# Causal mask of the second sequence: added by TensorE instead of VectorE

## What was changed

The matmul form of the mask is used in both sequences; the VectorE branch is no longer reached.

```diff
             diag = j >= TT * ci
-            pe_mask = diag and s == 0
+            pe_mask = diag
             P.op("tensor", lambda e, j=j, bA=bA, off=off, pm=pe_mask: e.matmul(
                 bA[0:128, off:TC], latd[0:64, 128 * j:128 * j + 128],
                 qp[0:64, off:TC], start=True, stop=not pm,
```

## What the kernel has to compute

```python
latent = einsum('btc,rc->btr', hidden_states, basis_w)
head_mats = core_sym[None] / H + (head_residual - head_residual.mean(0))
lt = einsum('btr,hrs->bhts', latent, head_mats)
att = einsum('bhts,bus->bhtu', lt, latent) / sqrt(R)
att = where(causal, att, -inf)
att = softmax(att, axis=-1)
y = (att @ v) @ o_w.T + o_b
x = layernorm(x + y)
x = layernorm(x + ffn(x))        # sign(w) * alpha weights, exact gelu
```

## Where the time went without the edit

| | before |
|---|---|
| time, median of 2 runs | 3615.64 us (3612.4 to 3618.87) |
| time of the profiled execution | 3616.51 us |
| its span, slowest core | 3614.7 us |
| TensorE matmul busy | 2279.2 us (63%) |
| VectorE busy | 1097.2 us (30%) |
| ScalarE busy | 1134.0 us (31%) |
| mean granted TensorE clock, this core | 0.779 |
| chain that ended last, by engine | PE 47%, DMA 22%, DVE 13%, ACT 10% |

### Its profile

How to read it: one execution, slowest core, us unless ns; L and a number is a source line. 1 busy time by engine, 2 the same in 40 slices (tenths; PEclk the granted TensorE clock), 3 DMA queues, 4 the chain that set the end, 5 groups by cost and what they waited for, 6 DMA issues and landing times.

```text
span 3614.7 us, 37056 instructions; the slowest of 8 cores (3581.6 to 3614.7 us)
## 1 busy us (share of the span) xinstructions
PE 2279.2 (63%) x12954; PEld 1245.1 (34%) x12954; DVE 1097.2 (30%) x1706; ACT 1134.0 (31%) x1647; POOL 92.5 (3%) x158
## 2 busy tenths in 40 slices
PE   1212567757767668676656577666667677676665
PEld 0100233434343433434334343433333343423443
DVE  2354323142222322122252424242333423233100
ACT  0233213412445216461113114422335115462120
POOL 1111000000000000000000000000000000000000
PEclk9555677878788878887768787777778787887877
DMA  6899322322232321312223222321222221312233
GB/s 123 251 258 247 105 65 65 102 82 60 70 94 62 91 59 47 91 50 88 66 81 88 77 66 86 91 84 53 74 82 73 70 69 49 94 47 70 83 110 99
DMA packets 331548, 327.27 MB, mean 91 GB/s; under 512 B 16621, under 2 KB 304365, under 8 KB 331370
## 3 DMA queue, kind: packets, MB, share of 16 engines
q1 hardware_dynamic: 302362, 303.80, 28.5%
q0 software_dynamic: 29008, 21.11, 4.1%
HBM read 310.96 MB, written 25.17 MB: 93 GB/s over the span
## 4 chain that ended last, share of the span: by engine, by line
PE 47%; DMA 22%; DVE 13%; ACT 10%; issue 6%; POOL 1%; DVEq 0%; SPq 0%; ACTq 0%; POOLq 0%
PE pFW L987 13%; PE pSX L932 10%; DMA sw2b<-sw2scr 9%; DMA sw1b<-sw1scr 5%; ACT Pp L709 4%; PE pO L726 4%; PE pO L585 3%; PE pSW L818 3%; PE pO L731 3%; PE pSW L659 3%; DMA sw2scr<-x2T 3%; DMA sw1scr<-x2T 3%; DVE bnsc L790 2%; DVE lrec L738 2%; PE pSX L659 2%
## 5 line engine op out<-in xcount | busy, mean ns | idle before, releaser
L987 PE MATMUL pFW<-hbuf,sw2b 128*128 128x256 bf16 x4096 | 668.9, 321 | 203.9 <-DMA sw2b<-sw2scr 197.3
L932 PE MATMUL pSX<-x2T,sw1b 128*128 128x256 bf16 x4096 | 509.9, 282 | 157.4 <-DMA sw1b<-sw1scr 132.5
L987 PEld LDWEIGHTS pFW<-hbuf,sw2b 128*128 128x128 fp8e4 x4096 | 444.6, 113 | 428.2 <-issue 302.8
L932 PEld LDWEIGHTS pSX<-x2T,sw1b 128*128 128x128 fp8e4 x4096 | 385.9, 100 | 281.6 <-issue 214.5
L948 ACT ACTIVATE hbuf<-pSX,b1c_s,al1c 128x256 bf16<-128x256 f32 x512 | 287.0, 563 | 257.5 <-PE pSX L932 257.2
L709 ACT ACTIVATE Pp<-pSW,negmc 128x1024 bf16<-128x1024 f32 x256 | 284.9, 1113 | 190.3 <-PE pO L731 87.6
L659 PE MATMUL pSW<-qp,latd 64*128 64x512 bf16 x320 | 139.4, 436 | 285.6 <-ACT Pp L709 134.5
L726 PE MATMUL pO<-Pp,Vt 128*65 128x512 bf16 (+3 forms) x640 | 267.7, 419 | 75.4 <-ACT Pp L716 74.7
L738 DVE CAST lrec<-pO 1x1024 bf16<-1x1024 f32 x64 | 78.2, 1222 | 682.9 <-PE pO L731 457.6
L731 PE MATMUL pO<-Pp,Vt 128*65 128x512 bf16 (+3 forms) x640 | 257.7, 405 | 0.0
L709 ACT ACTIVATE Pp<-pSX,negmc 128x1024 bf16<-128x1024 f32 x192 | 213.3, 1111 | 64.6 <-PE pO L731 64.3
(11 more groups left out here) (116 smaller groups left out, 2289.7 us busy)
## 6 DMA issues: line engine op xcount, KB each, us to landing
sw2b<-sw2scr SPq DMA_DIRECT2D x512, 256.0 KB, 2.7
sw1b<-sw1scr SPq DMA_DIRECT2D x128, 512.0 KB, 4.2
xres<-hs SPq DMA_DIRECT2D x32, 512.0 KB, 4.2
out<-outb SPq DMA_DIRECT2D x32, 512.0 KB, 2.8
xT<-hsT POOLq DMA_DIRECT2D x16, 512.0 KB, 7.2
hbuf<-w1n SPq DMA_DIRECT2D x16, 512.0 KB, 8.4
hbuf<-w1t SPq DMA_DIRECT2D x16, 512.0 KB, 8.9
y2t<-w1t SPq DMA_DIRECT2D x16, 512.0 KB, 7.3
```

Of the source, the lines that this page charges most:

```text
L932: bank=bank, toff=toff: e.matmul(bank[:, 0:HF], sw1b[par][:, k, 128 * cl:128 * cl + 128], x2T[:, k, toff:toff + HF], start=(k == 0), stop= ...
L987: stp=stp: e.matmul(bank[:, boff:boff + HF], sw2b[par][:, hcl, 128 * dc:128 * dc + 128], hbuf[:, hc, :], start=stt, stop=stp),
```

## Timing with the edit

Faster: a run takes 0.79% less time than it did.

| | before | after |
|---|---|---|
| time, median | 3619.37 us (19 runs) | 3593.49 us (20 runs) |
| ratio | | 0.9921, 95% interval 0.9901 to 0.9941 |
| mean span of the eight cores, profiled execution | 3597.6 us | 3573.5 us |
| span of core 7, the slowest | 3614.7 us | 3603.4 us |
| TensorE busy, core 7 | 2279.2 us | 2312.0 us |

The kernel became 0.8% faster, some 28 us, which is clear of the noise (the interval ends at 0.9941), although TensorE, the busier engine, does more work. Medians are over all executions, while ratios compare only executions outside a slower state that either kernel can fall into.

A forecast was written before the change was run, and what follows sets the result against it. TensorE was the fuller engine (63% busy, VectorE 30%); what counted was which of them the exponential waits for. Between -5.5 and +2 us, chunk 0 unpriced, it took -1 us: 3615 us, range 3600 to 3630 us.

The forecast's parts named there:

- The trace holds the answer nearly whole, since both sequences do the same work in chunks 1 to 3.: Chunks 1 to 3: 1064.26 us with masks on TensorE, 1069.73 on VectorE; with chunk 2 pairs, between -5.5 and +2 us.
- With chunk 0 left unpriced, I take -1 us in all.: Whole kernel: -1 us picked between -5.5 and +2 us from chunks 1 to 3, nothing for chunk 0; 3615 us.
- The exponential of that block is held back anyhow: 512-wide diagonal block: exponential starts some 2.4 us after VectorE's second 0.7 us pass, because ScalarE first evacuates a feed-forward result.
- The rival that all added TensorE work comes onto the path (3682 us): Second sequence: TensorE, below full clock, does not absorb the mask matmuls; all 66 us added; slower by over 2%, chance 0.03.

## Review

### Why the prediction was wrong

**The main cause.** The gain is made in chunk 0 of the second sequence, which went from 199.9 to 178.9 us, while the mean span of the cores fell from 3597.6 to 3573.5 us. In that chunk the first key blocks of every pair cross the diagonal. Their VectorE mask passes stood behind the normalization of the pair before (a reciprocal of 3.35 us), the exponential stood behind the passes, and TensorE, whose order is fixed in the program, stood behind the exponential, idle for up to 5.5 us. The gap cost twice: the wait itself, and the clock, granted at 1.00 before it and at 0.50 for the 5.2 us behind it. Mask matmuls let the exponential start sooner and fill part of the gap. On the mean of the cores TensorE's waits for the first exponentials fell from 27.1 to 5.6 us, which covers the 15.5 us of mask matmuls and leaves 6.0 us. Its other work in the chunk fell from 119.3 to 105.2 us of busy time, 14.1 us, at a granted clock up from 0.69 (first three pairs) and 0.73 (pairs five to seven) to 0.76 and 0.88. Runs bear out both parts. With the reciprocal cut from 512 to 16 columns the chunk fell by 6.3 us and the clock stayed low (0.70 and 0.73). With twelve idle matmuls put into each gap of the otherwise unchanged kernel it fell by 14.1 us, though the exponentials started no earlier, and the clock rose to 0.81 and 0.92. Both together gave 19.5 us. Net of the work added, the larger part is the clock.

**"The trace holds the answer nearly whole, since both sequences do the same work in chunks 1 to 3."** Before the change the first sequence already had its masks on TensorE and the second on VectorE, so their times were compared. The comparison held for those chunks: it gave -5.5 to +2 us, and they fell by 2.9 us on the mean of eight cores, within the scatter of kernels that are unchanged there (1057.6 to 1066.0 us). There the diagonal blocks come last in a pair, when VectorE has long been idle; before the change, the pass read in chunk 3 ran after 14.7 us of VectorE idle time. The sum hides two shifts outside the scatter, though: chunk 1 alone went from 196.4 to 200.4 us (194.7 to 197.9 in the unchanged ones), chunk 3 from 260.3 to 254.9 us (258.8 to 263.0). Why was not looked into.

**"With chunk 0 left unpriced, I take -1 us in all."** This is the step that failed (3615 us was forecast, 3593.49 us measured). The answer from three chunks was carried over to the fourth, the only one where every block is diagonal and the masks open the pair. It had no partner in the first sequence, whose chunk 0 runs beside the preparation of the weights (256 us on the mean of the cores instead of 200), and so the easy comparison skipped it. The total of -1 us, against some -28 us measured, was thus the answer for three chunks, with nothing put down for the fourth and no reason given. Two things pointed there. ScalarE's exponentials had waited on VectorE's mask pass (7.7 us in three pairs of chunk 0, two waits, the longest 5.0). And those stretches had lower granted clocks (0.69 and 0.74 on the slowest core) than the same pairs of every later chunk of that sequence (0.76 to 0.92). With the masks moved in chunk 0 alone the chunk took 177.4 us, the whole gain.

**"The exponential of that block is held back anyhow"**, and so VectorE's two passes cost nothing. This was true of the one 512-wide block that was read, in chunk 3 and behind a feed-forward evacuation on ScalarE. In chunk 0 the mask passes held it back: the time from query copy to first exponential, summed over eight pairs, fell from 29.5 to 17.7 us. With the masks of only the first two blocks of a pair moved, the chunk took 176.2 us; those of the third and fourth block were indeed hidden.

**The rival that all added TensorE work comes onto the path (3682 us).** It was rightly held unlikely. In chunk 0 TensorE was busy for 119.3 us before and 120.7 us after on the mean of the cores, with 15.5 us of mask matmuls in it.

**What stays open.** How much of the higher clock comes from the earlier exponential, and how much from the added matmuls as such. Matmuls help by themselves only in part: with mask matmuls and VectorE passes both in place the clock rose about halfway (0.72 and 0.81), but the passes then started later, TensorE had 8.6 us more to do, and the chunk took 200.2 us. Each kernel was profiled once, and 0.8 us of the chunk's 20.9 us and some 3 us of the 24.1 us of mean span are not assigned to anything.

### What to carry to other kernels

A comparison inside the trace is only as wide as the stages it covers; price the stage without a twin by itself, above all where the moved instruction stands at the head of an in-order chain. Ask of each moved operation what stands before it in its engine's queue at that very place, not how busy the engine is. Price a gap in TensorE's stream of matmuls by its length and by the slow matmuls behind it; if it cannot be closed, matmuls without use in it can pay.

### What the runs showed of the hardware

Idle matmuls made a kernel faster: twelve of 512 columns in each of eight pairs took 14.1 us off a chunk of 199.9 us (whole kernel 0.9951, interval 0.9929 to 0.9974). A gap of 2.6 us without a matmul (the clock fell within it, from 1.00 in its first 1.1 us to 0.50 in its last 0.8 us) was followed by 5.5 us of dense matmuls at a granted clock of 0.50 (1.2 GHz), just as one of 5.3 us was followed by 5.2 us at 0.50. That activity releases the clock and idleness lowers it is what the Trainium skill states in "TensorE: Matmul & The Clock Gate", section "What's actually happening"; the trace agrees with both levels.
